# Eighteen gather buffers in place of ten, and one arrival semaphore per pair of chunks in place of four, in the edge stage of a two-layer graph network

**Profiler page.** How to read it: one execution, slowest core, us unless ns; L and a number is a source line. 1 busy time by engine, 2 the same in 40 slices (tenths; PEclk the granted TensorE clock), 3 DMA queues, 4 the chain that set the end, 5 groups by cost and what they waited for, 6 DMA issues and landing times.

```text
span 2868.8 us, 34084 instructions
## 1 busy us (share of the span) xinstructions
PE 1345.9 (47%) x9754; PEld 1213.0 (42%) x9755; DVE 1615.9 (56%) x6972; ACT 250.4 (9%) x706; POOL 1607.7 (56%) x1678
## 2 busy tenths in 40 slices
PE   6999889243333333434333334343333343433361
PEld 4777677143333333333333333333333333333340
DVE  6667676355555555555555555555555555555557
ACT  1221156000000000000000000000000000000014
POOL 2000023566666666666666666666666666666656
PEclk9999968555555555555555555555555555555565
DMA  8889903444344343444444434444444344444311
GB/s 292 302 304 357 324 8 118 152 125 125 120 119 120 120 120 116 125 124 121 120 119 120 120 117 123 125 120 120 120 120 120 117 120 128 120 119 121 109 43 45
DMA packets 223573, 398.40 MB, mean 139 GB/s; under 512 B 87535, under 2 KB 108432, under 8 KB 223255
## 3 DMA queue, kind: packets, MB, share of 16 engines
q0 software_dynamic: 75072, 205.10, 24.8%
q1 hardware_dynamic: 144175, 183.08, 18.8%
q10 hardware_dynamic: 4136, 8.03, 0.8%
HBM read 381.18 MB, written 14.87 MB: 138 GB/s over the span
## 4 chain that ended last, share of the span: by engine, by line
DVE 39%; issue 37%; PE 15%; DVEq 5%; another core or an unknown queue 1%; POOL 1%; ACT 1%; ACTq 1%; DMA 0%; SPq 0%; POOLq 0%
DVE bank L327 15%; DVE weighted L333 10%; DVE bank L323 8%; PE bank L291 7%; DVEq L1228 2%; PE bank L298 2%; PE bank L880 2%; DVE sums L342 2%; DVEq L1210 2%; DVE onehot_t L1199 1%; PE bank L852 1%; PE bank L831 1%; DVEq L342 1%; PE bank L889 1%
## 5 line engine op out<-in xcount | busy, mean ns | idle before, releaser
L554 POOL DMA_INDIRECT x_rows<-src_table,lane_src x940 | 889.6, 946 | 488.7 <-issue 268.4
L318 PE MATMUL bank<-ring,onehot_t 120*128 120x128 bf16 x1564 | 197.7, 306 | 1401.7 <-issue 1345.4
L554 POOL DMA_INDIRECT ring<-src_table,lane_src x624 | 590.3, 946 | 302.2 <-issue 178.5
L318 PEld LDWEIGHTS bank<-ring,onehot_t 120*128 120x128 bf16 x1564 | 151.4, 137 | 1425.1 <-issue 1392.9
L327 DVE SCALAR_TENSOR_TENSOR bank<-bank,we_all 128x128 f32<-128x128 f32 x1564 | 413.0, 320 | 382.7 <-issue 374.8
L342 DVE TENSOR_TENSOR sums<-sums,bank 128x128 f32 (+1 forms) x782 | 189.0, 242 | 594.7 <-issue 542.4
L338 PE MATMUL bank<-weighted,x_rows 128*128 128x40 f32 x1880 | 420.6, 412 | 0.0
L338 PEld LDWEIGHTS bank<-weighted,x_rows 128*128 128x128 f32 x1880 | 415.2, 333 | 0.2 <-DVE weighted L333 0.2
L333 DVE TENSOR_SCALAR weighted<-bank,lane_dst,weight 128x40 f32<-128x40 f32 x1564 | 371.2, 308 | 1.2 <-ACT weight L755 1.2
L327 DVE DVE_READ_ACCUMULATOR bank<-bank,we_all 128x1 f32 x1564 | 203.7, 130 | 163.5 <-issue 161.5
L338 PE MATMUL bank<-weighted,ring 128*128 128x40 f32 x1248 | 279.2, 412 | 1.0 <-DVE weighted L333 1.0
(11 more groups left out here) (134 smaller groups left out, 982.1 us busy)
## 6 DMA issues: line engine op xcount, KB each, us to landing
ring<-in_edge_attr SPq DMA_DIRECT2D x195, 512.0 KB, 5.5
ring<-rel_table SPq DMA_DIRECT2D x97, 512.0 KB
x_rows<-src_table,lane_src POOLq DMA_INDIRECT x940
ring<-dst_table SPq DMA_DIRECT2D x391, 32.0 KB
ring<-src_table,lane_src POOLq DMA_INDIRECT x624
src_table<-ring SPq DMA_DIRECT2D x12, 512.0 KB, 3.7
dst_table<-ring SPq DMA_DIRECT2D x12, 384.0 KB, 2.6
h_cols<-in_x_t ACTq DMA_DIRECT2D x1, 3125.0 KB, 14.2
```

The source lines that it names most:

```text
L318: last = eng.matmul(out[:, j, :], hot_t[:, j, :], win, start=True, stop=True, skip_group_check=True)
L554: eng.indirect_dma_start(gathered(c)[:, j, :], None, src_table, bass.IndirectOffsetOnAxis(ap=lane_src[:, t:t + 1], axis=0)).then_inc(gathe ...
```

**Timings so far.**

- time, median of 3 (lowest to highest): 2870.59 us (2868.9 to 2872.71)
- profiled execution: 2870.59 us, span 2868.8 us
- busy share PE / DVE / ACT / POOL: 47% / 56% / 9% / 56%
- gathers (940 into `x_rows`, 624 into `ring`): 1564, mean 946 ns
- first and last start of a gather: 511.3 us, 2757.6 us
- granted TensorE clock from 1200 to 2400 us: 0.50

**Reference program.**

```python
h_src = h[row]
ef = jnp.concatenate([h_src, h[col]], axis=1)
edge_weights = jax.nn.sigmoid(jax.nn.relu(ef @ We1 + be1) @ We2 + be2)[:, 0]
aggr = jax.ops.segment_sum(edge_weights[:, None] * h_src, col, num_segments=n)
gate = jax.nn.sigmoid(jnp.concatenate([h, aggr], axis=-1) @ Wg + bg)
h_new = gate * aggr + (1.0 - gate) * h
return _ln(h_new, g2, bt2)
```

**Modification.** The ring of gather slots gets 18 entries in place of 10: the six of `x_rows`, the six of `ring`, and six of `counts` (the second half of `sums`), which was free in this stage. GpSimd may thus be up to nine pairs ahead of `wsum`, where it was five. The arrivals of a pair's eight gathers are counted on one semaphore in place of one for each j, so VectorE waits once in `logits` in place of four times. The gathers themselves, their order and all arithmetic stay.

```diff
-    V_SLOTS, G_SLOTS, Q_SLOTS, Q_BATCH = 8, 10, 16, 4
+    V_SLOTS, G_SLOTS, Q_SLOTS, Q_BATCH = 8, 18, 16, 4
...
-        gather_in = [[sem(f"s_gather_in{i}_{j}") for j in range(J)] for i in range(G_SLOTS // 2)]
+        gather_in = [sem(f"s_gather_in{i}") for i in range(G_SLOTS // 2)]
...
                 for j in range(J):
                     t = c * J + j
                     eng.indirect_dma_start(gathered(c)[:, j, :], None, src_table,
-                                           bass.IndirectOffsetOnAxis(ap=lane_src[:, t:t + 1], axis=0)).then_inc(gather_in[c % G_SLOTS // 2][j], 16)
+                                           bass.IndirectOffsetOnAxis(ap=lane_src[:, t:t + 1], axis=0)).then_inc(gather_in[c % G_SLOTS // 2], 16)
...
             def logits(q):
                 need(eng, "hidden", q)
-                for j in range(J):
-                    eng.wait_ge(gather_in[q % (G_SLOTS // 2)][j], 16 * sum(len(pair_chunks(i)) for i in range(q % (G_SLOTS // 2), q + 1, G_SLOTS // 2)))
+                eng.wait_ge(gather_in[q % (G_SLOTS // 2)], 16 * J * sum(len(pair_chunks(i)) for i in range(q % (G_SLOTS // 2), q + 1, G_SLOTS // 2)))
```

**Outcome.** The kernel now needs 0.59% more time.

The changed kernel takes 2888.68 us (median of 6 runs, 2883.92 to 2894.27) against 2870.89 us for the kernel before (6 runs, 2868.9 to 2876.2). The ratio is 1.0059, with a 95% interval of 1.0043 to 1.0075: slower by 0.6%, 17 to 18 us. The profiled execution took 2892.39 us, with a span of 2890.5 us, 21.7 us over that of before; the traces are compared on these spans.

A forecast was written before the change was run, and what follows sets the result against it. The prediction took GpSimd's gathers to bound the edge stage. From 2870.6 us it took 7 us for the removed opening wait and nothing for fewer semaphore waits: 2864 us, range 2850 to 2877 us.

The forecast's parts named there:

- GpSimd sets the pace: Edge stage: GpSimd's gathers of 0.946 us, with their gaps, fix 22.9 us for two pairs of chunks.
- The 3.2 us gap belongs to the gathers: Edge stage: GpSimd's gap before every sixteenth gather, 95 times, 309.8 us in all, is no buffer wait and stays.
- Equal length: Edge stage: nearly all of the 95 gaps have the same length, read as no wait for a free buffer.
- The deeper ring removes the pause of 10.68 us, and two thirds of that reach the end: Edge stage opening: GpSimd's one wait at 572.34 us goes, which takes about 7 us off the time.
- The fewer semaphore waits, valued at nothing: Edge stage: three waits fewer for each pair shorten VectorE's queue, worth nothing while GpSimd holds the pace.
- The other side: Edge stage opening: unpaused gathers delay window loads and VectorE's first pairs for good, about 2880 us; chance of slower 0.15.

The follow-up runs named there:

- the first four experiments: Changed kernel held to five pairs (ratio 1.0005), to five then nine (1.0067), to three (1.0013); kernel before with half of each gathered row (2899.49 us).
- the last two: Changed kernel held to seven pairs (ratio 1.0026); kernel before without window loads after the first ring (2864.45 us).

**Why the prediction was wrong.**

**The main cause.** The change made the kernel 0.6% slower (2888.68 against 2870.89 us) because GpSimd may run nine pairs ahead in place of five. With all of the change kept and only the run-ahead held to five pairs, the loss was gone: ratio 1.0005 (0.9996 to 1.0015) to the kernel before on the same chip. Held to seven it was 1.0026, and held to five up to pair 60 and released to nine from there on it was 1.0067 (1.0051 to 1.0084). To get further ahead GpSimd has to gather for longer without a pause, 72 gathers in the opening in place of 40 (or 56 in place of 16 near pair 60). During such a stretch the other engines crawl: from 562 to 612 us TensorE did 46 matmuls in place of 120 and VectorE 36 instructions in place of 138. They then stay 24 to 45 us behind to the end of the gathers. The longer lead buys nothing for this: with five pairs ahead VectorE already never waited for a gather from 600 to 2800 us, and two pairs take 22.9 us in the steady part with five pairs ahead as with nine. At the last gather seven pairs are still without their weights, in place of three.

**"GpSimd sets the pace": half right.** The prediction read the 22.9 us for two pairs of chunks, 16 gathers and one gap of 3.2 us, as GpSimd's own rate. The period is as read, and it stayed with more slots. But the gap is not GpSimd's own, and a GpSimd that finishes early doesn't end the stage: the last gather came 5.8 us earlier and the last sum 20.4 us later.

**"The 3.2 us gap belongs to the gathers": wrong, and this is the misreading behind the rest.** It is the wait for the sum of the pair five before. The profile had three signs of it. Every one of the 96 gaps over 0.6 us stands before the first gather of a pair, where the wait is in the code. None stands among the first 40 gathers, which have no such wait, though 16 fit in more than twice. And the trace records TensorE's increment of that semaphore at 595.0 us, with the gather starting at 595.29 us; in the whole trace each of the 96 gaps ends 0.26 us after such an increment. The matmuls of that sum are drawn much earlier, in this row of the kernel before:

```profile
579.78 3.58 PE L338 MATMUL bank<-weighted,x_rows 128*128 128x40 f32 x16
```

The ends of matmuls are modelled, and here the increment came 11.6 us after the drawn end of 583.36 us. That fits with the releaser being called only "remote": these waits were not for something outside the engines' work, as the name was explained ahead of the prediction, but for TensorE. Equal length had been taken as proof of a fixed cost; here it was a loop in step with itself: GpSimd stops for want of a sum, the others get on once it has stopped, the sum arrives, and GpSimd goes on for 16 gathers. Holding the run-ahead to three pairs changed the gaps to 151 and shortened them, and the first stood behind 24 gathers. It did not make the kernel faster (ratio 1.0013), because VectorE then waited for late gathers, 916.6 us in all.

**"The deeper ring removes the pause of 10.68 us, and two thirds of that reach the end": wrong, and this is the term of the sum that failed.** The pause moved from behind 40 gathers to behind 72 and measured 10.59 us. The term was worth 7 us off the time, and the share of two thirds was an assumption with no row behind it. GpSimd's gain was 5.8 us at its last gather, and none of it reached the end. The sum also had no term for what the longer stretch of gathers does to the other engines; it measured 26.2 us more work behind the last gather.

**The fewer semaphore waits, valued at nothing: right as far as measured.** With the new slots and the shared semaphore but a run-ahead of five the ratio was 1.0005. That is the two together; neither was measured alone. The Trainium skill ("DMA: Bandwidth & Descriptors", section "Why a DMA increments its semaphore by 16 and not by 1") warns of several transfers on one semaphore where the wait is for less than all of them, and advises one semaphore for each slot in flight. The changed kernel has one for each pair of slots and waits for the full count of its eight gathers; by the measured ratio that costs nothing here.

**The other side, named but under-weighted.** The prediction's strongest counter-case was that the opening burst goes on without its pause, that the first pairs come later, and that this is never made up: about 2880 us, with a chance of 0.15. That is close to what happened, at 2889 us. It differs in two points. It is not an opening matter, as the release at pair 60 showed, and part is made up, since after the last gather a pair takes 6.2 to 6.7 us where it takes 11.5 beside the gathers.

**Where the 21.7 us between the two profiled spans went.** The gathers ended 5.8 us earlier, the work behind the last gather grew by 26.2 us (15.3 to 41.5), and 1.3 us came behind the edge stage: -5.8 + 26.2 + 1.3 = 21.7. The 26.2 us are those of four more pairs behind the last gather, at 6.2 to 6.7 us each.

**What stays open.** Why a stream of gathers slows the others isn't settled. With half the bytes in each row the period stayed at 23.2 us for two pairs, and with the window loads left out at 22.9 us (one run each), so neither of these is the cause. No run changed the number of gathers, or spaced them out. The clock isn't the cause either: it was granted at 0.50 in both traces in the stretches compared. The Trainium skill ("DMA: Bandwidth & Descriptors", section "SWDGE vs HWDGE vs iDMA") says that GpSimd writes the descriptors of its own DMAs into rings kept in SBUF, memory that the other engines use too. No run here shows whether that plays a part.

**What to carry to other kernels.**

More buffers for a producer help only if the consumer is held up by late data. Here VectorE waited 916.6 us for gathers with three pairs ahead and not at all with five, so nine could give nothing. Look for such waits first, and then at whether the consumer slows down while the producer works: if it does, a longer run-ahead is bought with the consumer's time, and what counts at the end is the work left behind the last transfer (15.3 us with five pairs, 41.5 us with nine). A wait of constant length is not proof of a fixed cost: see whether it stands only where the code has a wait, whether it is missing where the code has none, and whether an increment of the awaited semaphore comes just before it ends.

**What the runs showed of the hardware.**

- Under a stream of GpSimd's indirect gathers (one in 1.25 us) VectorE's dot products came one instruction in 1.4 us in the opening of both kernels, where they otherwise start 0.25 us apart, though nothing in the code makes them wait. TensorE was hit too: 46 matmuls in place of 120 from 562 to 612 us. In the steady part of the changed kernel it is stop and go. In the 6.4 us just after a pause the engines ran freely, beside gathers; from 1619 to 1634 us they did little, though VectorE had a free stretch of 5.6 us in it (1624.25 to 1629.9 us, dot products 0.25 us apart). The two stretches after the change:

```profile
1611.80:1618.20 6.40, 4.38 (x24) 4.27 (x24) 5.91 (x29) 0.36 (x2) 4.76 (x5) 0.50 0.60 183
1619.00:1634.00 15.00, 3.69 (x16) 3.80 (x14) 5.61 (x27) 0.00 (x0) 9.74 (x11) 0.50 0.36 102
```

  The busy share of the DMA engines is 0.60 where the engines run freely and 0.36 where they crawl, so the slow stretches are not those with the most load on the DMA engines.
- SyncE's DMA issues are slowed too, in the opening of both kernels. Four window loads, which take about 1.9 us to issue in many places of the steady part, took 12.61 us in the kernel before and 13.31 us after the change:

```profile
548.02 13.31 SPq L469 DMA_DIRECT2D ring<-dst_table  x4
```

- The kernel before took 2898.5 us on the chip of the first four experiments and 2873.0 us on that of the last two (2870.9 us beside the changed kernel): 0.9% between two chips is more than the effect studied.
